# Attention scores computed two units at a time in halves of the rows, with two copies moved to other engines

**Profile.** How to read it: one execution, slowest core, us unless ns; L and a number is a source line. 1 busy time by engine, 2 the same in 40 slices (tenths; PEclk the granted TensorE clock), 3 DMA queues, 4 the chain that set the end, 5 groups by cost and what they waited for, 6 DMA issues and landing times.

```text
span 1755.4 us, 37051 instructions
## 1 busy us (share of the span) xinstructions
PE 1586.9 (90%) x12712; PEld 1389.3 (79%) x12712; DVE 1202.0 (68%) x2843; ACT 1234.8 (70%) x2859; POOL 828.1 (47%) x888
## 2 busy tenths in 40 slices
PE   6999889996699999999995999999995599999997
PEld 4776666774599999999994776666763599999996
DVE  4665666656577777777775777787866666666664
ACT  4877667773588888888872776666773477777775
POOL 4223343333365566566553113333223477777775
PEclk8999999997799999999997999999997799999999
DMA  3222222122787777778762223332222588888883
GB/s 105 50 49 73 67 68 72 49 59 66 195 265 235 230 228 232 225 226 236 224 197 71 75 80 100 94 92 67 82 60 98 177 223 237 221 228 223 227 236 100
DMA packets 208988, 256.56 MB, mean 146 GB/s; under 512 B 29555, under 2 KB 156788, under 8 KB 208800
## 3 DMA queue, kind: packets, MB, share of 16 engines
q1 hardware_dynamic: 186048, 218.22, 43.1%
q0 software_dynamic: 21120, 34.39, 7.5%
q10 hardware_dynamic: 1632, 1.58, 0.3%
HBM read 194.54 MB, written 45.74 MB: 137 GB/s over the span
## 4 chain that ended last, share of the span: by engine, by line
PE 73%; DVE 11%; issue 5%; POOL 3%; ACT 3%; DMA 3%; another core or an unknown queue 1%; SPq 1%; POOLq 0%; ACTq 0%; DVEq 0%
PE ps L408 19%; PE ps L409 18%; PE ps L410 18%; PE ps L469 6%; PE ps L552 4%; PE ps L563 2%; DVE mx L1091 2%; POOL xs_scr L1342 1%; DMA U<-xs_scr 1%; PE ps L494 1%; PE ps L487 1%; PE ps L533 1%; PE ps L423 1%; DVE X L1014 1%
## 5 line engine op out<-in xcount | busy, mean ns | idle before, releaser
L1214 POOL TENSOR_TENSOR KXR<-U,KXR 128x1024 fp32r<-128x1024 f32 (+1 forms) x156 | 353.1, 2264 | 280.8 <-ACT KXR L747 182.1
L408 PE MATMUL ps<-QR,KXR 128*128 128x256 f32 x1248 | 362.0, 290 | 6.5 <-DVE QR L1218 6.3
L410 PE MATMUL ps<-QR,KXR 128*128 128x256 f32 x1248 | 355.9, 285 | 0.0
L409 PE MATMUL ps<-QR,KXR 128*128 128x256 f32 x1248 | 355.6, 285 | 0.0
L747 ACT ACTIVATE KXR<-U 128x1024 fp32r<-128x1024 f32 (+1 forms) x312 | 287.8, 948 | 80.2 <-PE ps L410 47.9
L695 ACT ACTIVATE U<-ps,mx 128x128 f32<-128x128 f32 x1024 | 296.2, 394 | 21.6 <-DVE mx L1091 21.2
L1091 DVE TENSOR_REDUCE mx<-ps 128x4 f32<-128x512 f32 x256 | 175.2, 686 | 131.4 <-PE ps L410 49.4
L408 PEld LDWEIGHTS ps<-QR,KXR 128*128 128x128 f32 x1248 | 242.3, 194 | 8.6 <-DVE QR L1218 7.6
L409 PEld LDWEIGHTS ps<-QR,KXR 128*128 128x128 f32 x1248 | 242.1, 194 | 0.0
L410 PEld LDWEIGHTS ps<-QR,KXR 128*128 128x128 f32 x1248 | 241.8, 194 | 0.0
L702 ACT ACTIVATE U<-ps 128x512 f32<-128x512 f32 x256 | 162.2, 633 | 58.9 <-remote 41.5
(11 more groups left out here) (202 smaller groups left out, 4004.2 us busy)
## 6 DMA issues: line engine op xcount, KB each, us to landing
U<-in_wpack SPq DMA_DIRECT2D x234, 512.0 KB
U<-in_wpack SPq DMA_DIRECT2D x78, 256.0 KB
KXR<-U SPq DMA_DIRECT2D x512, 32.0 KB
U<-xs_scr SPq DMA_DIRECT2D x39, 258.0 KB
U<-xs_scr SPq DMA_DIRECT2D x39, 257.0 KB
U<-in_ctx_t SPq DMA_DIRECT2D x16, 512.0 KB, 5.1
U<-ys_scr SPq DMA_DIRECT2D x32, 256.0 KB, 3.6
XR<-in_L_ffn_b SPq DMA_DIRECT2D x39, 128.0 KB
```

The source lines that it names most:

```text
L408: e.matmul(o, wh, xh, start=first, stop=False)
L409: e.matmul(o, wh, xl, start=False, stop=False)
L410: return e.matmul(o, wl, xh, start=False, stop=done)
L1214: e.tensor_tensor(w_cols(L, WL, n), w_raw(L, n), hi, ALU.subtract).then_inc(*l_w[n](L, i))
```

**Timings so far.**

| | before |
|---|---|
| time, median of 3 runs (lowest, highest) | 1761.98 us (1759.83, 1763.62) |
| profiled execution, its time | 1757.21 us |
| profiled execution, its span | 1755.4 us |
| TensorE busy | 1586.9 us (90%) |
| VectorE busy | 1202.0 us (68%) |
| ScalarE busy | 1234.8 us (70%) |
| GpSimd busy | 828.1 us (47%) |
| chain that ended last: PE, DVE, issue, POOL, ACT | 73%, 11%, 5%, 3%, 3% |

**Reference program.**

```python
x = x + tanh(g_xattn[0]) * attention0(layernorm(x), ctx, ctx)         # 16 heads of 16
x = x + tanh(g_ffn[0])   * moe0(layernorm(x))                         # top 2 of 8, 256 -> 1024 -> 256
x = x + tanh(g_xattn[1]) * attention1(layernorm(x), ctx, ctx, mask)   # key mask and causal mask
x = x + tanh(g_ffn[1])   * moe1(layernorm(x))                         # top 2 of 8, gated, 256 -> 512 -> 256

# in an attention, for each sequence and head:
scores = q @ k.T / sqrt(16)
out = softmax(scores) @ v
```

**Change tried.**

- TensorE computes the scores of two units at once, on even steps only and at the end of the step, after the products with the values. The two units of a pair have their keys in rows 0 to 63 and 64 to 127 of `KX`; each matmul now contracts over these 64 rows alone, and the matmuls of the two units alternate, into two of the three banks. A pair waits for the exponentials of the units three before either of its units.
- The copy of the transposed weights out of PSUM is made by VectorE for every fourth unit, by ScalarE for the others.
- The second copy of the normed rows is made by GpSimd, but for the last two groups, where ScalarE still makes it.
- The second half of the key projection runs one step earlier.

```diff
--- before.py
+++ after.py
@@ -124,7 +124,7 @@
 PARTS = [Part(g, 0, G) for g in range(NG - 1)] + [Part(NG - 1, 0, G - 1), Part(NG - 1, G - 1, G)]
 NU = 4 * B
 FIRST, LAST = -8, 148
-X0, Q0, K0, V0 = (6, 7), (8, 9), (0, 2), (10, 11)
+X0, Q0, K0, V0 = (6, 7), (8, 9), (0, 1), (10, 11)
 
 
 def grp(s, k):
@@ -285,7 +285,8 @@
         m_o, a_o = mark("m_o", bats), mark("a_o", bats)
         m_ot, m_op = mark("m_ot", range(B)), mark("m_op", range(B))
         m_lt, m_lg, m_rk = mark("m_lt", prt2), mark("m_lg", prts), mark("m_rk", prts)
-        v_mx, a_p, a_pt = (mark(n, units) for n in ("v_mx", "a_p", "a_pt"))
+        v_mx, a_p = (mark(n, units) for n in ("v_mx", "a_p"))
+        a_pt, v_pt = (mark(n, [k for k in units if (k[1] % 4 == 1) == v]) for n, v in (("a_pt", False), ("v_pt", True)))
         a_xt, v_xt, a_q, v_q, a_k, v_k, a_v = (mark(n, gt2) for n in ("a_xt", "v_xt", "a_q", "v_q", "a_k", "v_k", "a_v"))
         a_ct, v_st1 = (mark(n, grps) for n in ("a_ct", "v_st1"))
         p_ct, v_ct = mark("p_ct", [k for k in grps if k != (1, 0)]), mark("v_ct", [(1, 0)])
@@ -296,9 +297,10 @@
         v_on, v_xup = mark("v_on", bats), mark("v_xup", bats)
         p_xb, a_ot, v_ot = (mark(n, range(B)) for n in ("p_xb", "a_ot", "v_ot"))
         v_yl = mark("v_yl", range(B))
-        v_rs2, a_xr, p_tok, v_lg, v_sel, v_ga1, a_gx, v_ga, v_rk, v_pi = (
-            mark(n, prts) for n in ("v_rs2", "a_xr", "p_tok", "v_lg", "v_sel", "v_ga1", "a_gx", "v_ga", "v_rk", "v_pi"))
+        v_rs2, p_tok, v_lg, v_sel, v_ga1, a_gx, v_ga, v_rk, v_pi = (
+            mark(n, prts) for n in ("v_rs2", "p_tok", "v_lg", "v_sel", "v_ga1", "a_gx", "v_ga", "v_rk", "v_pi"))
         v_xr = mark("v_xr", prts)
+        a_xr, p_xr = (mark(n, [k for k in prts if (k[1] < NG - 2) == v]) for n, v in (("a_xr", False), ("p_xr", True)))
         a_lt = mark("a_lt", prt2)
         v_pd, v_tl = mark("v_pd", LL), mark("v_tl", LL)
         m_x, a_x, v_x, v_xi = (mark(n, tiles) for n in ("m_x", "a_x", "v_x", "v_xi"))
@@ -361,7 +363,7 @@
         pt_place, pt_before, turns = {}, {}, []
         for s in range(FIRST, LAST):
             if 0 <= s < NU:
-                turns.append((("p", s), a_pt, s))
+                turns.append((("p", s), v_pt if s % 4 == 1 else a_pt, s))
             if (b := bat(s, 6)) is not None:
                 turns.append((("o", b), v_on, b))
         for n, (use, _, _) in enumerate(turns):
@@ -378,13 +380,16 @@
             if use in before:
                 w.wait_ge(*before[use])
 
+        def pt_out(L, i):
+            return (v_pt if i % 4 == 1 else a_pt)[L, i]
+
         def ct_low(L, g):
             return (v_ct if (L, g) == (1, 0) else p_ct)[L, g]
 
         def banks_out(w, L):
 
             w.wait_ge(*a_p[L, NU - 1])
-            w.wait_ge(*a_pt[L, NU - 1])
+            w.wait_ge(*pt_out(L, NU - 1))
             w.wait_ge(*v_on[L, B - 1])
             w.wait_ge(*a_v[L, NG - 1, 1])
             w.wait_ge(*v_rk[(L,) + PARTS[-1].key])
@@ -441,6 +446,31 @@
                     ins = three(e, place[L, "v", g, h][:, j * 256:(j + 1) * 256], (CT[:, 0, t, bs], CT[:, 1, t, bs]),
                                 (WR[:, 2, 0, t], WR[:, 2, 1, t]), t == 0, t == 1)
             ins.then_inc(*m_v(L, g, h))
+
+        def pe_scores(e, w, L, i):
+
+            b, m = i // 4, (i // 2) % 2
+            g, js, banks = b // G, slice(b % G * 128, b % G * 128 + 128), (SB_[i % 3], SB_[(i + 1) % 3])
+            w.wait_ge(*v_q[L, g, 1])
+            if i == 0:
+                for n in range(2):
+                    w.wait_ge(*a_v[L, 0, n])
+            w.wait_ge(*d_k[b % 2][L, b, 7])
+            for n in range(2):
+                if i + n >= 3:
+                    w.wait_ge(*a_p[L, i + n - 3])
+            for q, k in ((0, 0), (0, 1), (1, 0)):
+                for z, bank in enumerate(banks):
+                    hs = slice(64 * z, 64 * z + 64)
+                    ins = e.matmul(bank[:, :], QR[hs, g % 2, q, m, js], KX[hs, b % 2, k, m, 4 * z:4 * z + 4, :].rearrange("p h k -> p (h k)"),
+                                   start=(q, k) == (0, 0), stop=L == 0 and q == 1)
+                    if L == 0 and q == 1:
+                        ins.then_inc(*m_s(L, i + z))
+            if L == 1:
+                w.wait_ge(*v_mk[g])
+                w.wait_ge(*s_ir[0])
+                for z, bank in enumerate(banks):
+                    e.matmul(bank[:, :], IR[:, :], MK[:, g % 2, b % G:b % G + 1, :].to_broadcast([128, 4, 128]), start=False, stop=True).then_inc(*m_s(L, i + z))
 
         def pe_first(e, w, L):
 
@@ -468,24 +498,6 @@
                     for h in range(4):
                         ins = e.transpose(bank[:, h * 128:(h + 1) * 128], PB[:, i % 3, h], ident)
                     ins.then_inc(*m_t(L, i))
-                if 0 <= s + 4 < NU:
-                    i = s + 4
-                    b, m, z = i // 4, (i // 2) % 2, i % 2
-                    g, j, bank = b // G, b % G, SB_[i % 3]
-                    w.wait_ge(*v_q[L, g, 1])
-                    if i < 2:
-                        w.wait_ge(*a_v[L, 0, i])
-                    w.wait_ge(*d_k[b % 2][L, b, 7])
-                    if i >= 3:
-                        w.wait_ge(*a_p[L, i - 3])
-                    js = slice(j * 128, j * 128 + 128)
-                    kh, kl = (KX[:, b % 2, p, m, 4 * z:4 * z + 4, :].rearrange("p h k -> p (h k)") for p in range(2))
-                    ins = three(e, bank[:, :], (QR[:, g % 2, 0, m, js], QR[:, g % 2, 1, m, js]), (kh, kl), True, L == 0)
-                    if L == 1:
-                        w.wait_ge(*v_mk[g])
-                        w.wait_ge(*s_ir[0])
-                        ins = e.matmul(bank[:, :], IR[:, :], MK[:, g % 2, j:j + 1, :].to_broadcast([128, 4, 128]), start=False, stop=True)
-                    ins.then_inc(*m_s(L, i))
                 if (b := bat(s, 6)) is not None:
                     bank = pt_place["o", b]
                     w.wait_ge(*a_o[L, b])
@@ -543,7 +555,7 @@
                     b, m, z = i // 4, (i // 2) % 2, i % 2
                     g, j = b // G, b % G
                     v = (2 * g + j // 2) % 3
-                    w.wait_ge(*a_pt[L, i])
+                    w.wait_ge(*pt_out(L, i))
                     w.wait_ge(*a_v[L, g, j // 2])
                     if i % 4 == 0 and b:
                         w.wait_ge(*a_o[L, b - 1])
@@ -552,6 +564,8 @@
                         ins = e.matmul(OB[32 * h:32 * h + 32, (i % 4) * 128:(i % 4) * 128 + 128], VA[:, v, j % 2, hh * 17:hh * 17 + 32],
                                        PT[:, i % 3, h], start=True, stop=True)
                     ins.then_inc(*m_av(L, i))
+                if s % 2 == 0 and 0 <= s + 4 < NU:
+                    pe_scores(e, w, L, s + 4)
 
         def pe_turn_x(e, w, L, i):
             bank = XB[i % 2]
@@ -694,7 +708,7 @@
                     for h in range(4):
                         ins = e.activation(PB[:, i % 3, h], SB_[i % 3][:, h * 128:(h + 1) * 128], ACT.Exp, bias=mx[:, i % 4, h:h + 1], scale=-1.0)
                     ins.then_inc(*a_p(L, i))
-                if 0 <= s < NU:
+                if 0 <= s < NU and s % 4 != 1:
                     i = s
                     w.wait_ge(*m_t[L, i])
                     if i >= 3:
@@ -720,7 +734,7 @@
                             if p.lo == 0 and g:
                                 w.wait_ge(*m_lg[L, g - 1, 0])
                             e.activation(LT[:, t, cs], place[L, "lt", p.key, t][:, cs], ACT.Copy).then_inc(*a_lt(*k, t))
-                    if s == p.lt[1]:
+                    if s == p.lt[1] and g >= NG - 2:
                         w.wait_ge(*v_xr[k])
                         if p.lo == 0 and 0 < g < NG - 1:
                             w.wait_ge(*d_sc[(g - 1) % 2][L, g - 1, 0, 1, G - 1])
@@ -1089,6 +1103,11 @@
                     if i >= 4:
                         w.wait_ge(*a_p[L, i - 4])
                     e.tensor_reduce(mx[:, i % 4], SB_[i % 3][:, :].rearrange("p (h k) -> p h k", h=4), AX.X, ALU.min).then_inc(*v_mx(L, i))
+                if 0 <= s < NU and s % 4 == 1:
+                    w.wait_ge(*m_t[L, s])
+                    if s >= 3:
+                        w.wait_ge(*m_av[L, s - 3])
+                    e.tensor_copy(PT[:, s % 3].rearrange("p h k -> p (h k)"), pt_place["p", s][:, :]).then_inc(*v_pt(L, s))
                 if (b := bat(s, 7)) is not None:
                     w.wait_ge(*m_o[L, b])
                     o = pt_place["o", b][:, :].rearrange("p (h d) -> p h d", d=32)
@@ -1334,10 +1353,12 @@
                             tok = cst[:, k0 + p.bs.start:k0 + p.bs.stop]
                             ins = e.tensor_scalar(xr(g)[:, z, p.js, D:D + 1].rearrange("p g o -> p (g o)"), tok, 1.0, None, ALU.mult)
                         ins.then_inc(*p_tok(*k))
+                        if g < NG - 2:
+                            e.tensor_copy(xr(g)[:, 1, p.js, 0:D], xr(g)[:, 0, p.js, 0:D]).then_inc(*p_xr(*k))
```

(2 more changed lines are left out.)

**Effect.** The edit cost 3.8% of the run time.

The kernel became slower: 1829.7 us (median of 10 runs, 1818.1 to 1837.8) against 1762.7 us (10 runs, 1755.5 to 1767.4), a ratio of 1.038 (95% interval 1.035 to 1.041), 67 us. The profiled execution took 1827.56 us, its span 1825.8 us.

A forecast was written before the change was run, and what follows sets the result against it. The prediction took attention to be bound mostly by TensorE's own sequence, 91 to 92 us of 100. Overlap saves 90 us, half is kept: 1762 - 45 = 1717 us, between 1682 and 1770, chances 0.76 faster, 0.07 same, 0.17 slower.

The forecast's parts named there:

- The overlap of the row halves: Score matmuls: two on different row halves run together, a pair costs one unit's 0.70 us, 128 x 0.70 = 90 us go.
- half of it would come through, 45 us: Whole kernel: of the 90 us of score matmul time saved, half is kept, 1762 - 45 = 1717 us.
- The step that failed: Attention: its time is mostly TensorE's own sequence, so cut matmul time shows; the gain lies in steps with projections.
- TensorE's 91%: Both attention stretches: TensorE is the fullest engine, 91 to 92 us of 100, so cutting matmul time should show.
- The loop over three banks: Score banks: a pair waits for both earlier units' exponentials, some 3.1 us per pair; a light pair, 3.3 us, gains little.
- The sum's 1.14 us for four exponentials: Term of the 3.1 us per pair over three score banks: four exponentials 1.14 us, given as 4 x 0.39 as means.
- The strongest rival: Scores: halves run one after the other, TensorE waits 0.2 us more per pair, about 25 us, 1787 us; slower: chance 0.17.
- VectorE's copies were priced by their busy time: Weight copies moved to VectorE: 64 x 0.63 = 40 us off ScalarE.
- its limit: VectorE in the second layer: the moved copies bring it from 79 to about 84 us in less than 100, near its limit.
- GpSimd's copies of the rows: GpSimd, taking the second copy of the normed rows: said only to be half idle; no cost was given.

**Why the prediction was wrong.**

**The main cause of the slowdown is the place of the scores in TensorE's order.** The change puts them behind the step's projections. VectorE begins each step with the reduction of a score unit, and takes the projections' results out of PSUM behind it; so with late scores it stands idle while finished projections wait, and TensorE's next projection waits for the bank. Two runs show it. With nothing changed in the kernel before but that one unit's scores stand at the end of the step (and the second key projection one step earlier, as in the change), it took 1842.9 us, 89 us more. And in the changed kernel with ScalarE making all weight copies, 61 us slower than before, moving VectorE's evictions ahead of the reduction on odd steps left 20 us. VectorE's idle time ahead of the reductions was 131.4 us before, 229.2 after the change (251.9 with ScalarE making all weight copies), 306.4 with single scores last and 75.2 with the evictions first. It is a sign of late scores, not the loss itself: with 75.2 us the kernel is still 20 us slower than before. The Trainium skill, TensorE: Matmul & The Clock Gate, section "Architectural detail: the array is 16× 32×32, not 1× 128×128", says that VectorE's queue is strictly first in, first out; the trace agrees, since an eviction whose input was ready at 302.12 us began at 304.10, behind a reduction and a copy.

The two attentions share the loss unequally, by one trace of each kernel. The first took 376 us before and 419 after, the second 366 and 393. With ScalarE making all weight copies they took 396 and 410. So the paired scores, their overlap counted in, lost 20 us in the first attention and 44 in the second, and in the first the copies, which stand ahead of the same evictions in VectorE's queue, make over half of the loss. Alone in the kernel before, the copies made the first 27 us longer and the second 6. The overlap gave 16 us in the first attention and 1 in the second, where the pairs over all rows took 412 and 411; these two traces are 18 us apart, the medians 28.

Point by point:

- *The overlap of the row halves, 0.70 us a pair and 90 us in all, was right as matmul time.* A pair took 0.89 us over halves and 1.59 over all rows in the same place. The Trainium skill, TensorE: Matmul & The Clock Gate, section "Part 3: Packing small matmuls — row/col tiling", has several matmuls run concurrently in tiles of the array; the trace agrees, with 1.59/0.89 = 1.8 times. Over the whole program the score matmuls were busy for 133.3 us over halves and 217.8 over all rows, 85 us apart.
- *That half of it would come through, 45 us, failed.* Put back to all rows in the same order, the scores made the kernel 28 us slower, so 28 us of 90 reached the end in this order; with the evictions first it was not measured. And the order that the overlap needs costs more: with pairs over all rows the kernel was 86 us slower than before (GpSimd's copies and the earlier key projection included). 86 - 28, and some 6 for VectorE's copies, which the intervals don't tell from nothing, make the 67 us, to within the runs' scatter.
- *The step that failed is the price of the order.* The prediction counted only a loop over three banks, 3.1 us per pair of light steps (those without projections), and took the steps with projections as TensorE's own work, from which saved matmul time can be taken off. It read TensorE's 91% as a limit by TensorE, and did not ask which engine frees the banks of the projections, and what stands ahead of that in this engine's queue.
- *The loop over three banks was not the main cost.* In the changed kernel TensorE waited 1.5 us of 300 in the first attention for the exponentials ahead of a pair, and 11.0 of 393 in the second, where it had been 6.1 of 366. A long wait of this kind is what one gets by putting the pair ahead of the projections: 63.2 us of 300, and 147 us slower than before. Pairs on odd steps avoid it and still were 72 us slower, with the reduction waiting 113.3 us of 300 for scores that stand behind the projections of the step before. The sum's 1.14 us for four exponentials is not four means of 0.39 us, which make 1.56; they overlap, and the busy time of their group gives 4 x 114.3/395 = 1.16.
- *The strongest rival, that the halves run one after the other, did not happen.* Its direction was right and its time, 1787 us, too low, for another reason.
- *VectorE's copies were priced by their busy time.* Alone they made the kernel 28 us slower: VectorE copies for 44.0 us and stands still for 45.0 us ahead of the copies until the transposes are there, while its idle time ahead of the reductions fell by only 27. In the changed kernel taking them out gave 6 us, within the intervals, in the two traces as the sum of 23 us won in the first attention and 17 lost in the second. VectorE did not come near its limit either: in the second layer's 100 us it went from 79 to 77 busy, not to 84.
- *GpSimd's copies of the rows cost nothing that the runs tell from noise, as expected:* with and without them the kernel with pairs had ratios of 1.034 and 1.033.

What stays open: the 20 us that remain with the evictions first. They lie in the second attention, which took 388 us against 366 before, while the first took 372 against 376. TensorE waits in the second for the exponentials ahead of a pair (17.3 us, 6.1 before), so that there the loop over three banks does show, for VectorE's eviction of the transposed rows (13.1 us) and for ScalarE's copies of the outputs (9.8 us); nothing was tried against them. The evictions were not put first together with pairs on odd steps, and the earlier key projection was not tried alone: it is in every kernel with pairs or late scores. With the evictions first, where it stands too, the first attention is no slower than before, so there it costs no more than the overlap and the new order give back.

The granted clock is a rival that no run separates. It averaged 0.96 and 1.00 in the two attentions before, and 0.93 and 0.94 after. As an estimate from these means, TensorE was at the lower of its two levels, half the higher, for 30 us before and 106 after; if all of the 76 us between them was matmul work on the path, 38 us of the 67 are the clock's; it can't be all of the loss. With the evictions first the same estimate for the second attention (0.94 of 388 us) gives up to 23 us, as much as is left there. First before, then after, 1000 to 1300 us, the clock in the third column from the end:

```profile
1000.00:1300.00 300.00, 278.99 (x2201) 203.67 (x2200) 233.23 (x692) 214.54 (x609) 90.29 (x208) 1.00 0.30 83
```

```profile
1000.00:1300.00 300.00, 254.27 (x1988) 172.32 (x1988) 216.75 (x626) 183.87 (x533) 83.36 (x188) 0.93 0.29 81
```

**What to carry to other kernels.**

Before an instruction is moved in one engine's order, find the instruction of the next engine that consumes it, and read what stands behind that one in its queue: here a reduction at the head of VectorE's step passed the lateness of the scores on to evictions that had nothing to do with them. A busy share of 91% does not say that time saved on that engine comes off the end; 28 us of 90 did here. When a stage's producers are reordered, its consumers' queues have to be reordered with them; here that alone was worth some 38 us. And look at the stages one by one: a sum near nothing, such as the 6 us of VectorE's copies, can be a loss in one stage and a gain in another.

**What the runs showed of the hardware.**

Two fp32r matmuls of 512 columns on row halves of the array, into different banks, overlap: three rounds of two took 0.89 us, six matmuls over all rows 1.59. VectorE takes 0.69 us to copy 128x512 from PSUM, ScalarE 0.62 to 0.63. The granted clock of TensorE, between its levels of 1.2 and 2.4 GHz, was 1.00 in 1000 to 1300 us before (the higher level throughout), when TensorE was busy for 279.0 us, and 0.93 after (a part of it at the lower), when it was busy for 254.3 us.
